# Zeroing the expert buffer ahead of the second max-row transfer instead of after it, in an attention and mixture-of-experts block

## The chip, the cores and the metric

The kernel runs on one core of a Trainium2 chip. Its metric is the device time of one execution in microseconds (us), and the number quoted is the median of several executions. TensorE (PE) multiplies matrices into PSUM, VectorE (DVE) reduces and subtracts, ScalarE (ACT) computes exponentials and copies PSUM to SBUF, GpSimd (POOL) masks and normalises, and SyncE (SP) issues nearly all transfers. A transfer (DMA) is put on a queue by the engine that issues it, and 16 DMA engines move its bytes.

## The reference

The input x has 8 batches of 512 tokens with 256 features. The kernel computes one pre-norm transformer layer:

```
n  = layernorm(x)
Q, K, V = n WQ^T, n WK^T, n WV^T          # 16 heads of 16
p  = softmax(Q K^T / 4, causal)
x1 = x + (p V) WO^T
m  = layernorm(x1)
shared = silu(m A^T) * (m B^T) C^T * sigmoid(m g^T)      # width 704
top 2 of 16 experts by softmax(m G^T), weights normalised to 1
out = x1 + shared + sum over the two experts of weight * (silu(m E1) * (m E2)) E3
```

All of it is in 32-bit floats. Products that must be exact are done as three matmuls of split operands (high by high, high by low, low by high).

## The kernel before, in words

There are two programs, one after the other: attention with the gate (`build_attention`), and the shared and expert layers (`build_ffn`). The change is in the first.

Attention is a software pipeline over the 8 batches. What PE does is written out by hand in the list `TURN` (lines 58 to 69): one turn holds steps of several batches side by side, and PE, ACT and DVE run through the same list in order. POOL and SP have loops of their own over the turns (`it` from 0 to 8). An engine waits only on semaphores, and its own instructions run in order, so that whatever stands behind a waiting instruction waits too.

The 16 heads are two units of 8 (`u` 0 and 1). For each batch and unit:

- `Q` and `K` are projected, split and written to DRAM by SP (`stack_out_of_sbuf`, line 293, six transfers of 256 KB), and read back in another layout (`stack_back`, line 302, two of 1024 KB). The tiles that they land in are `q_st` and `k_st`; for one of the two buffers these are views of `stacks`, and the trace then names them `stacks`.
- `max` steps: PE computes scores with the queries as rows, DVE reduces them to the negative maximum of every query (line 607). DVE's work here needs both stacks.
- `mT`: PE transposes the maxima to rows (line 747), ACT copies them to `max_rows_of` (line 530), and SP copies them into one row of each half of the query stack: `max_rows` (line 311, two transfers of 8 KB at line 315, semaphore `max_row_in[u]`). Through this row the matmul itself subtracts the maximum.
- `S` steps: PE computes the scores again with the keys as rows (line 728), and the first step of each batch and unit waits for those two transfers (line 721). ACT takes the exponentials (line 544), POOL masks the diagonal blocks (line 425), and `PV` multiplies with the values (line 739).

In a turn `it`, `mT` of unit 1 stands at line 67 of the list (`("mT", 0, 1)`), and the first `S` step of unit 1 (`("S", 0, 1, 0, 0)`) ten entries behind it, nearly at the end of the turn. The last steps of the batch are finished in the next turn.

SP's turn is the function `body` (line 332). In order it issues: the load of a later batch of x, the load of x for the residual, the writes of `Q` and `K` of unit 0 of the next batch, the max rows of unit 0, the read back of these stacks, the writes and the read back of unit 1 of the next batch, the write of x1 of the batch before (line 357, it waits for the last `O` step), the max rows of unit 1 (line 362, waits for `mT`), and the write of the normalised x1 (line 368). Last in each turn come the zeros (lines 369 and 370): `zero_rows(n)` (line 318) writes 512 KB of zeros from the tile `zeros` to `xg_dram`, the buffer in which the second program gathers the rows of each expert. There are 20 such writes, three in each of the turns 0 to 5 and two in turn 6. Nothing in attention reads `xg_dram`; SP waits for all 20 at the end of the first program (line 389).

Of the kernel before, what the change touches and what calls it, by code (L numbers as in the profile page):

```python
# [181 lines left out]
def build_attention(nc, ctx, ident, stacks, projected, w_lo, x, wq, wk, wv, wo, gates, shared_up, shared_down, logits_all, top, index,  # L182
# [89 lines left out]
    ZERO_DMAS = MOE_TILES // 4  # L272

    def stacks_ready(b):
        return 16 * READS_U * (b + 1)
# [15 lines left out]
    @block.sync  # L291
    def _(sp):
        def stack_out_of_sbuf(b, u):
            sp.wait_ge(freed["dve"], plan.freed("K", (b, u))[1])
            if b:
                sp.wait_ge(stack_in[u], stacks_ready(b - 1))
            for op, parts in enumerate((Q_PARTS, K_PARTS)):
                rows = qk_dram[u, op].rearrange("(hd n) s t -> hd s n t", n=PARTS)
                for n, part in enumerate(parts):
                    sp.dma_start(rows[:, :, n, :], qk_sb[u][:, op, part].bitcast(f32)).then_inc(stack_out, 16)  # L300

        def stack_back(b, u):
            sp.wait_ge(stack_out, 16 * WRITES_U * (UNITS * b + u + 1))
            if b == 0 and u == 0:
                sp.wait_ge(const_rows_out, 32 * UNITS)
            if b >= 2:
                sp.wait_ge(scores_ready, GROUPS * PAIRS * (UNITS * (b - 2) + u + 1))
            for op, dst in enumerate((q_st[u][b % 2], k_st[u][b % 2])):
                sp.dma_start(dst[:, :, :].bitcast(f32), qk_dram[u, op]).then_inc(stack_in[u], 16)

        def max_rows(b, u):
            sp.wait_ge(freed["act"], plan.freed("mT", (b, u))[1])
            for half in range(HALVES):
                row = half * ROWS + PART_M
                sp.dma_start(q_st[u][b % 2][row:row + 1].bitcast(f32).rearrange("o s t -> o (s t)"),
                             max_row[u][half * SLOTS_U:(half + 1) * SLOTS_U, :].bitcast(f32)).then_inc(max_row_in[u], 16)

        def zero_rows(n):
            if n == 0:
                sp.wait_ge(zeros_made, 1)  # L320
            sp.dma_start(xg_dram[n * 4:(n + 1) * 4].rearrange("t p d -> p t d"), zeros[:, :].unsqueeze(1).to_broadcast([P, 4, D])).then_inc(zero_rows_out, 16)

        def shared_weights(n):
            src, hi, _ = chunks[n]
            if n == 0:
                sp.wait_ge(scores_ready, GROUPS * PAIRS * UNITS * (B - 1))
                sp.wait_ge(stack_out, 16 * WRITES_U * UNITS * B)
            if n >= 2:
                sp.wait_ge(shared_lo, n - 1)
            sp.dma_start(stage[:, n % 2, 0:src.shape[1]], src).then_inc(shared_in[n % 2], 16)  # L330

        def body(it):
            before, this, after = it >= 1, it < B, it + 1 < B
            if it + 2 < B:
                sp.wait_ge(xn_done, it + 2)
                sp.dma_start(xb[:, :, :], x_v[it + 2]).then_inc(x_in, 16)
            if before:
                if it >= 2:
                    sp.wait_ge(x1_out, 16 * (it - 1))
                    sp.wait_ge(xn2_done, it - 1)  # L340
                sp.dma_start(x1[:, :, :], x_v[it - 1]).then_inc(xres_in, 16)
            if after:
                stack_out_of_sbuf(it + 1, 0)
            if this:
                max_rows(it, 0)
            if it == B - 1:
                shared_weights(0)
                shared_weights(1)
                sp.wait_ge(xn2_out, 16)
                sp.dma_start(xn_f, xn2_v[0]).then_inc(first_in, 16)  # L350
            if after:
                stack_back(it + 1, 0)
                stack_out_of_sbuf(it + 1, 1)
                stack_back(it + 1, 1)
            if before:
                sp.wait_ge(freed["dve"], plan.freed("O", (it - 1, 1))[1])
                sp.dma_start(x1_v[it - 1], x1[:, :, :]).then_inc(x1_out, 16)
            if it == B - 1:
                shared_weights(2)
                shared_weights(3)  # L360
            if this:
                max_rows(it, 1)
            if it == B:
                shared_weights(4)
                shared_weights(5)
            if before:
                sp.wait_ge(xn2_done, it)
                sp.dma_start(xn2_v[it - 1], xn2[:, :, :]).then_inc(xn2_out, 16)
            for n in range(it * 3, min(it * 3 + 3, ZERO_DMAS)):
                zero_rows(n)  # L370

        sp.dma_start(xb[:, :, :], x_v[0]).then_inc(x_in, 16)
        for n, w in enumerate((wq, wk, wv, wo)):
            sp.dma_start(wstage[:, n], w).then_inc(weights_in[n], 16)
        sp.dma_start(gates_sb[:, :, :], gates).then_inc(gates_in, 16)
        sp.wait_ge(rows_made, 2)
        for u in range(UNITS):
            for op in range(2):
                sp.dma_start(qk_dram[u, op].rearrange("(hd n) s t -> n hd (s t)", n=PARTS)[PART_M], const_rows[:, op]).then_inc(const_rows_out, 16)
        sp.wait_ge(xn_done, 1)  # L380
        sp.dma_start(xb[:, :, :], x_v[1]).then_inc(x_in, 16)
        for u in range(UNITS):
            stack_out_of_sbuf(0, u)
            stack_back(0, u)
        for it in range(B + 1):
            body(it)
        sp.wait_ge(x1_out, 16 * B)
        sp.wait_ge(xn2_out, 16 * B)
        sp.wait_ge(zero_rows_out, 16 * ZERO_DMAS)
        sp.wait_ge(first_in, 16)  # L390
# [1202 lines left out]
```

## Time and profile before

| | |
|---|---|
| median of 3 executions | 818.95 us (818.8 to 822.21) |
| the profiled execution | 818.8 us |
| its span, first to last instruction | 817.1 us |
| granted TensorE clock, mean | 0.948 of full |
| PE busy | 723.2 us (89%) |
| PE weight loads busy | 568.4 us (70%) |
| DVE busy | 523.0 us (64%) |
| ACT busy | 400.3 us (49%) |
| POOL busy | 360.7 us (44%) |
| the zeros: writes, size, median from issue to landing | 20, 512 KB, 4.7 us |

Busy shares are over the whole span, of which attention is the first 459 us. PE's busy time is modelled from matmuls that overlap, so it tells where PE has work, not that it is at its peak. The profile also cuts the span in 40 equal slices and gives PE's busy tenths, the granted clock (9 is nine tenths or more) and the transfer rate for each:

```
PE   1479899999999999999986797989599999999997
PEclk9779999999999999999988598999799999999999
DMA  5657568386766838467221407777645545468763
```

A slice is 20.4 us. The turns of attention, some 48 to 50 us each, lie in slices 3 to 22.

### The profile page before, as it was taken

How to read it: one execution, taken by the hardware profiler on the slowest of the kernel's cores; microseconds unless marked ns; L12 is line 12 of the kernel's file. 1: busy time of each engine (PE TensorE's matmuls, PEld its weight loads, DVE VectorE, ACT ScalarE, POOL GpSimd, SP SyncE). 2: the span in 40 equal slices, each digit the busy share in tenths (PEclk: the TensorE clock that was granted, in tenths of full speed). 3: DMA queues.
4: the chain of work that ended last, by engine and by line, in shares of the span. 5: the costliest groups of instructions: out<-in, count | busy, mean ns of one | idle time of the engine just before them, and what ended most of it. 6: DMA issues, size and time to landing. Idle time of an engine off the chain costs nothing. (4 is left out here: it accounts for less than half of the span.)

```text
span 817.1 us, 17080 instructions
## 1 busy us (share of the span) xinstructions
PE 723.2 (89%) x5970; PEld 568.4 (70%) x5971; DVE 523.0 (64%) x1158; ACT 400.3 (49%) x777; POOL 360.7 (44%) x664
## 2 busy tenths in 40 slices
PE   1479899999999999999986797989599999999997
PEld 1356576676767667576653585878598999888886
DVE  6276687877878868787822385554454454466667
ACT  3116655566665656657563232343265665533222
POOL 5303637284572926636382207757300000077771
PEclk9779999999999999999988598999799999999999
DMA  5657568386766838467221407777645545468763
GB/s 155 237 218 263 182 238 285 139 279 205 255 213 238 262 125 308 160 234 231 88 89 30 139 8 264 234 242 276 213 132 178 181 153 180 130 212 275 242 202 128
DMA packets 102503, 159.72 MB, mean 195 GB/s; under 512 B 7712, under 2 KB 78368, under 8 KB 98208
## 3 DMA queue, kind: packets, MB, share of 16 engines
q1 hardware_dynamic: 96288, 141.99, 51.8%
q0 software_dynamic: 6144, 16.79, 6.1%
q8 instruction: 44, 0.72, 0.4%
q14 instruction: 27, 0.22, 0.1%
HBM read 86.66 MB, written 71.83 MB: 194 GB/s over the span
## 5 line engine op out<-in xcount | busy, mean ns | idle before, releaser
L607 DVE TENSOR_REDUCE neg_max<-ps_w 128x1 f32<-128x512 f32 (+3 forms) x352 | 201.1, 632 | 50.4 <-PE ps_w L712 50.3
L544 ACT ACTIVATE probs<-ps_w 128x512 f32<-128x512 f32 x320 | 164.1, 624 | 16.6 <-PE ps_w L728 16.3
L395 POOL TENSOR_TENSOR pool_scratch<-minus_half 1x1 f32<-1x1 f32 x190 | 35.0, 184 | 222.9 <-ACT probs L544 187.6
L1095 POOL DMA_INDIRECT ex<-yg_dram,slots x64 | 64.8, 1012 | 154.0 <-DMA yg_dram<-y 134.8
L425 POOL TENSOR_SCALAR_AFFINE_SELECT probs<-probs 128x256 f32<-128x256 f32 (+1 forms) x224 | 94.1, 431 | 0.0
L1083 POOL DMA_INDIRECT xg_dram<-srow,slots x64 | 66.8, 1044 | 53.4 <-DVE slots L1246 27.9
L739 PE MATMUL ps_w<-probs,v_aug 128*32 128x512 f32 (+3 forms) x1024 | 80.2, 456 | 2.6 <-POOL probs L425 2.6
L177 PE MATMUL ps_f<-stacks 128*128 128x512 f32 x176 | 73.2, 416 | 10.5 <-DVE xT_lo_f L1264 6.8
L1112 ACT ACTIVATE silu<-ps_f 128x512 f32<-128x512 f32 (+1 forms) x48 | 28.5, 594 | 104.5 <-PE ps_f L179 104.5
L179 PE MATMUL ps_f<-stacks 128*128 128x512 f32 x176 | 71.5, 406 | 0.0
L178 PE MATMUL ps_f<-xT_lo_f,stacks 128*128 128x512 f32 x176 | 71.4, 406 | 0.0
L1291 DVE TENSOR_TENSOR h<-ps_f,silu 128x512 f32<-128x512 f32 (+1 forms) x48 | 33.1, 690 | 48.0 <-ACT silu L1112 45.5
L739 PEld LDWEIGHTS ps_w<-probs,v_aug 128*32 128x32 f32 x1024 | 31.9, 113 | 44.7 <-issue 37.8
L552 ACT ACTIVATE o_raw<-ps_w 128x512 f32<-128x512 f32 x32 | 19.1, 598 | 81.8 <-PE ps_w L739 81.8
L177 PE MATMUL ps_f<-stacks,h_hi 128*128 128x256 f32 (+1 forms) x192 | 55.0, 286 | 1.0 <-DVE h_lo L1294 0.9
L712 PE MATMUL ps_w<-mask_rows,ident_rows 64*128 64x128 bf16 (+2 forms) x704 | 53.8, 231 | 0.0
L177 PE MATMUL ps_f<-ex,stacks 128*128 x160 | 48.4, 302 | 6.0 <-issue 4.3
L179 PE MATMUL ps_f<-stacks,h_lo 128*128 128x256 f32 (+1 forms) x192 | 53.5, 279 | 0.0
L178 PE MATMUL ps_f<-w_lo,h_hi 128*128 128x256 f32 (+1 forms) x192 | 53.5, 279 | 0.0
L704 PE MATMUL ps_w<-stacks 64*128 64x256 f32 (+3 forms) x256 | 41.8, 384 | 10.6 <-DMA stacks<-qk_dram 10.4
L177 PEld LDWEIGHTS ps_f<-stacks 128*128 128x128 f32 x176 | 34.6, 197 | 21.1 <-DVE xT_lo_f L1264 6.4
L1345 DVE TENSOR_TENSOR h<-ps_f,silu 128x256 f32<-128x256 f32 x40 | 17.0, 424 | 48.8 <-ACT silu L1140 48.8
(169 smaller groups left out, 1836.4 us busy)
## 6 DMA issues: line engine op xcount, KB each, us to landing
qk_dram<-projected SPq DMA_DIRECT2D x96, 256.0 KB, 3.4
stacks<-qk_dram SPq DMA_DIRECT2D x16, 1024.0 KB, 6.0
xg_dram<-zeros SPq DMA_DIRECT2D x20, 512.0 KB, 4.7
srow<-xg_dram SPq DMA_DIRECT2D x40, 256.0 KB, 2.8
q_st<-qk_dram SPq DMA_DIRECT2D x8, 1024.0 KB, 4.8
k_st<-qk_dram SPq DMA_DIRECT2D x8, 1024.0 KB, 8.0
projected<-experts SPq DMA_DIRECT2D x16, 384.0 KB, 5.1
yg_dram<-projected SPq DMA_DIRECT2D x20, 256.0 KB, 2.2
```

The lines of the kernel that those rows point to most:

```text
L177: pe.matmul(out, s_hi, m_hi, start=start, stop=False)
L178: pe.matmul(out, s_hi, m_lo, start=False, stop=False)
L179: return pe.matmul(out, s_lo, m_hi, start=False, stop=stop)
L395: ticks = Ticks(pool, pool_ticks, lambda: pool.tensor_tensor(out=pool_scratch[:, 0:1], in0=minus_half[0:1, 0:1], in1=minus_half[0:1, 0:1], ...
L425: masked = pool.affine_select(out=diagonal, in_=diagonal, compare_op=ALU.is_ge, fill=0.0, base=0, pattern=[[0, number], [1, P]], channel_m ...
L544: act.activation(probs[:, g, p * PAIR + half * BANK:p * PAIR + (half + 1) * BANK], ps_w[:, plan.bank(kind, which, half), :], ACT.Exp).then ...
L607: dve.tensor_reduce(out=neg_max[u][:, qt, first:first + len(heads)], in_=bank[:, 0:len(heads) * width].rearrange("p (h n) -> p h n", h=len ...
L704: pe.matmul(outs[half][:, i * width:(i + 1) * width], q_st[u][b % 2][rows, slot, qt * P:(qt + 1) * P], k_st[u][b % 2][rows, slot, 0:width] ...
L712: made = pe.matmul(blocks, ident_rows[rows, part, :], mask_rows[rows, part, first:P].unsqueeze(1).to_broadcast([ROWS, len(heads), P - first]),
L739: made = pe.matmul(out[hh * STRIP:(hh + 1) * STRIP, kt * P:S], v_aug[b % 2][:, kt, group * GH + hh, :], probs[:, g, pair * PAIR + col:pair ...
L1083: pool.indirect_dma_start(out=xg_rows, out_offset=bass.IndirectOffsetOnAxis(ap=slots[:, c, n:n + 1], axis=0), in_=srow[:, b % 2, t, :], in ...
L1095: pool.indirect_dma_start(out=back[:, m, c, :], out_offset=None, in_=yg_rows, in_offset=bass.IndirectOffsetOnAxis(ap=slots[:, c, m:m + 1], ...
```

## The change

The loop that issues the zeros is moved from the end of SP's turn to the place right behind the write of x1. It now stands ahead of the wait for the max rows of unit 1 and of their two transfers, ahead of the write of the normalised x1, and in the last turns ahead of the loads of shared weights (though in turns 7 and 8 the loop is empty). In turn 0, which has no write of x1, it stands right behind the read back of unit 1. The count, the size and the division over the turns stay. No other engine's program changes.

```
--- before.py
+++ after.py
@@ -355,6 +355,8 @@
             if before:
                 sp.wait_ge(freed["dve"], plan.freed("O", (it - 1, 1))[1])
                 sp.dma_start(x1_v[it - 1], x1[:, :, :]).then_inc(x1_out, 16)
+            for n in range(it * 3, min(it * 3 + 3, ZERO_DMAS)):
+                zero_rows(n)
             if it == B - 1:
                 shared_weights(2)
                 shared_weights(3)
@@ -366,8 +368,6 @@
             if before:
                 sp.wait_ge(xn2_done, it)
                 sp.dma_start(xn2_v[it - 1], xn2[:, :, :]).then_inc(xn2_out, 16)
-            for n in range(it * 3, min(it * 3 + 3, ZERO_DMAS)):
-                zero_rows(n)
```

## Rows read from the trace of the kernel before

**Rows 1.** PE's longest waits, 84 to 378 us: waited for, total, times, longest.
```profile
PE ps_w L177 <- DVE xT_lo L587: 10.5, 6, 1.8
PE ps_w L728 <- DVE neg_max L607: 0.6, 2, 0.5
```

**Rows 2.** Windows between first scores of unit 1: length, PE, PEld, DVE, ACT, POOL, PEclk, DMA.
```profile
84.47:133.29 48.82, 46.18 (x473) 31.81 (x474) 38.02 (x83) 29.88 (x59) 28.29 (x66) 1.00 0.63 220
133.29:183.01 49.72, 47.87 (x487) 33.46 (x484) 38.52 (x94) 30.21 (x59) 27.25 (x65) 0.97 0.65 224
183.01:231.33 48.32, 46.48 (x487) 32.68 (x484) 38.42 (x94) 30.11 (x59) 27.23 (x65) 1.00 0.66 230
231.33:279.68 48.35, 46.40 (x486) 32.60 (x484) 38.42 (x94) 30.10 (x59) 27.24 (x65) 1.00 0.66 230
279.68:329.50 49.82, 47.98 (x488) 33.71 (x484) 38.52 (x94) 30.22 (x59) 27.24 (x65) 0.97 0.65 223
329.50:377.74 48.24, 46.38 (x486) 32.60 (x484) 36.85 (x85) 30.10 (x59) 24.00 (x59) 1.00 0.65 219
```

**Rows 3.** Timeline of SP's issues: start, duration, line, what, count.
```profile
77.02 0.43 SPq L309 DMA_DIRECT2D k_st<-qk_dram  x1
81.70 1.31 SPq L315 DMA_DIRECT2D stacks<-max_rows_of  x2
...
123.58 0.43 SPq L357 DMA_DIRECT2D x_dram<-x  x1
...
171.75 0.43 SPq L309 DMA_DIRECT2D k_st<-qk_dram  x1
172.22 0.48 SPq L357 DMA_DIRECT2D x_dram<-x  x1
179.82 1.31 SPq L315 DMA_DIRECT2D stacks<-max_rows_of  x2
181.18 0.44 SPq L368 DMA_DIRECT2D xn_dram<-xn  x1
181.66 2.97 SPq L321 DMA_DIRECT2D xg_dram<-zeros  x3
...
367.31 0.43 SPq L357 DMA_DIRECT2D x_dram<-x  x1
...
394.56 1.20 SPq L315 DMA_DIRECT2D q_st<-max_rows_of  x2
```

**Rows 4.** Timeline of PE: start, duration, line; in brackets idle before, and releaser.
```profile
60.77 0.60 PE L747 MATMUL ps_w<-ident,neg_max 128*8 128x128 f32 x4 [2.77 <-DVE neg_max L607]
...
91.46 0.50 PE L177 MATMUL ps_w<-xT_hi,w_hi 128*128 128x512 f32 x1 [1.57 <-DVE xT_lo L587]
...
189.51 0.50 PE L177 MATMUL ps_w<-xT_hi,w_hi 128*128 128x512 f32 x1 [1.77 <-DVE xT_lo L587]
...
397.18 0.50 PE L728 MATMUL ps_w<-q_st,k_st 64*128 64x512 f32 x2 [0.30 <-DMA q_st<-max_rows_of]
```

**Rows 5.** DMA issues by line: count, KB each, median us from issue to landing.
```profile
k_st<-qk_dram SPq DMA_DIRECT2D x8, 1024.0 KB, 8.0
...
x_dram<-x SPq DMA_DIRECT2D x8, 512.0 KB, 8.8
xn_dram<-xn SPq DMA_DIRECT2D x8, 512.0 KB, 3.2
...
probs<-wo SPq DMA_DIRECT2D x1, 256.0 KB, 4.6
...
gates_sb<-gates SPq DMA_DIRECT2D x1, 17.0 KB, 4.3
```

**Rows 6.** Windows of single stretches: columns as in rows 2.
```profile
181.00:182.00 1.00, 1.00 (x16) 0.39 (x12) 0.90 (x3) 0.00 (x0) 0.92 (x3) 1.00 0.06 14
182.20:189.30 7.10, 5.54 (x68) 4.27 (x59) 5.73 (x14) 5.60 (x11) 6.81 (x14) 1.00 0.99 315
62.70:65.70 3.00, 3.00 (x14) 1.86 (x14) 1.56 (x4) 0.60 (x1) 0.00 (x0) 0.50 0.40 82
```

**Rows 7.** The tile k_st in turn 0, issued at 77.02: its time to landing.
```profile
DMA to landing us min/median/max: 7.0/7.0/7.0
```

More of the change, by code:

```diff
@@ L357, in body @@
                 sp.dma_start(x1_v[it - 1], x1[:, :, :]).then_inc(x1_out, 16)
+            for n in range(it * 3, min(it * 3 + 3, ZERO_DMAS)):
+                zero_rows(n)
             if it == B - 1:
@@ L368, in body @@
                 sp.dma_start(xn2_v[it - 1], xn2[:, :, :]).then_inc(xn2_out, 16)
-            for n in range(it * 3, min(it * 3 + 3, ZERO_DMAS)):
-                zero_rows(n)
         sp.dma_start(xb[:, :, :], x_v[0]).then_inc(x_in, 16)
```

## The prediction

> **What bounds the kernel now.** I read the page's busy shares first, then cut attention into its turns: each costs 48.2 to 49.8 us, of which PE is busy 46.2 to 48.0 and the next engine, DVE, 36.9 to 38.5 [rows 2]. Then I asked what PE waits for there: between 84 and 378 us its longest wait by total is for DVE's lower half of the transposed x, six times at most 1.8 us, the next comes to 0.6 us in all [rows 1], and no transfer is among them. So in the steady turns PE sets the time. Anything that makes PE idle in a turn is paid almost in full, and anything that only moves bytes elsewhere gains nothing unless PE waited for them.
>
> The windows are cut at the moment at which PE starts the first scores of unit 1, the step that needs the two small max-row transfers. That is the place the change comes near. The timeline of SP shows turn 2: the last read back is issued at 171.75, the write of x1 at 172.22, then nothing until the max rows are ready at 179.82, then the write of the normalised x1 at 181.18 and the three zeros at 181.66 [rows 3]. PE starts the scores at 183.01 [rows 2], 3.2 us after the first max-row issue. On an empty queue the same pair took 2.6 us: issued at 394.56 and PE released by it at 397.18 [rows 3, 4]. So the present slack of this transfer is about 0.6 us. It is the tightest hand-over of the turn, though it does not show as a wait.
>
> **Is the queue in order?** This decides everything. The write of x1 (512 KB) takes 8.8 us to land, the write of the normalised x1, of the same size, 3.2 us [rows 5]. The first stands behind the two 1024 KB read backs, the second behind almost nothing: in 181 to 182 us the DMA engines are 6% busy [rows 6]. At the start of the kernel the gates, 17 KB, take 4.3 us behind five larger loads, nearly the 4.6 of the 256 KB load right ahead of them [rows 5]. A transfer fifteen times smaller did not overtake. In turn 0 the last read back is issued at 77.02 and lands 7.0 later, at 84.0 [rows 3, 7], and the max rows, issued at 81.70, have released PE at 84.47 [rows 2, 3], at most 0.45 us behind it. That fits a queue in which the small pair goes last, and I take 0.4 us for this tail. Its bounds are 0 and 0.9: in turn 1 the write of x1 lands at 123.58 + 8.8 = 132.4, and PE starts at 133.29 [rows 2, 3, 5].
>
> The Trainium skill, "DMA: Bandwidth & Descriptors", section on queues, rings and completion order, says that each DMA engine takes its descriptors in ring order, but that completion is not first in, first out for the whole issuing engine: a small transfer that uses few of the 16 engines waits only for those. By the first half the max rows wait for the zeros, by the second they could be through earlier. The trace can't separate the engines here, but the stretch with the zeros shows all of them 99% busy [rows 6], so that no engine would be free early. This is the partial case among the rivals.
>
> **The change part by part.**
>
> Removed: the three zeros from the stretch 182.2 to 189.3. Nobody waits for what stood behind them (the two loads of x): no wait of PE for a transfer is among its waits of any size [rows 1]. The gain is 0; the faster rival below bounds it.
>
> Added: the same three writes 9 us earlier. SP issues them in 2.97 us [rows 3], from 172.7 to 175.7, while it has nothing to do until 179.82. The issue itself costs nothing; it would have to take more than 7.1 us to hold back the max rows. The wait for the tile of zeros is long over by turn 0. The write of the normalised x1 also moves behind them in the queue, and its buffer is free again only when it has landed; the next writer of it comes most of a turn later, so I put 0 (0 to 1 us).
>
> Moved: the max rows now stand behind 1.57 MB more. The stretch 182.2 to 189.3 holds the normalised x1 and the zeros at 315 GB/s and 99% busy [rows 6]. 1.573 MB at 315 GB/s are 5.0 us. So the max rows land at (landing of x1) + 5.0 + 0.4:
>
> - turn 0: 84.0 + 5.4 = 89.4 instead of 84.47: 4.9 us
> - turn 1: x1 issued at 123.58, + 8.8 = 132.4, + 5.4 = 137.8 instead of 133.29: 4.5 us
> - turn 2: 172.22 + 8.8 = 181.0, + 5.4 = 186.4 instead of 183.01: 3.4 us
> - turns 3 to 5 repeat turn 2, as their lengths say [rows 2]: 3 x 3.4 = 10.2 us
> - turn 6, with two zeros: 367.31 + 8.8 + 3.3 + 0.4 = 379.8 instead of 377.74: 2.1 us
>
> The sum is 25.1 us of PE standing still (starts from rows 2, issues from rows 3, landings from rows 5 and 7). Queued behind the waiting score step on PE are the second score step, the gate logits, the last max steps of the turn and then the whole next turn; ACT's exponentials wait for the scores, and its copy of the transposed x stands behind them, so that the 1.77 us wait that follows [rows 4] is shifted, not filled. DVE and POOL can work off some of theirs, but PE doesn't wait for them. Bounds: the fastest that the rows show is the write of x1 behind k_st, which lands at 171.75 + 8.0 = 179.75, and x1 at 181.0 [rows 3, 5], 1.3 us for 512 KB. Three zeros at that take 3.9 us, and with a tail of 0 the sum is 25.1 - 7.3 - 2.8 = 15.0. With a tail of 0.9 it is 28.6.
>
> **The clock.** A standing PE loses its clock. After the one gap of 2.77 us at 60.77 [rows 4] the granted clock was 0.50 in 62.7 to 65.7 [rows 6], the lower of the two levels, 1.2 instead of 2.4 GHz. After the 1.77 us gaps it fell in two of the six turns: those with 0.97 in the windows took 49.72 and 49.82, the full ones 48.32 and 48.35 [rows 2], so one fall costs 1.4 to 1.5 us. In turns 0 to 5 the new gap is 3.4 us or more, longer than the one that was followed by a fall; in turn 6 it isn't. That is six falls where there were two: 4 x 1.45 = 5.8 us. Bounds: none more (0), or one at the stall and one at the later gap of each turn, 12 x 1.45 = 17.4 us.
>
> Together 25.1 + 5.8 = 30.9 us. The profiled execution took 818.8 us, which is also the lowest of the three and 0.15 under the median, so 818.8 + 30.9 = 849.7, rounded to 850. Attention's end moves by this, and the second program starts later by as much with nothing changed in it.
>
> **The rivals.**
>
> 1. *The small transfer passes the large ones*, because requests of different transfers are served side by side. For it: 8 KB touch few engines, and the 8 KB pairs always landed in time. Against it: the gates and turn 0 above. The max rows would land as now, PE would not wait, and the time is 819 (818 to 821).
> 2. *It passes in part*: the engines that carry the 8 KB are through sooner, or the zeros go faster than 315 GB/s. With half of each stall (12.5 us) and no more falls of the clock the time is 831.
> 3. *The other side: the early zeros make the turn faster.* They now run beside the transfers from 172.7 on instead of beside the copies that end in the 1.77 us wait. At 91.46, where the zeros of turn 0 have just ended, the wait was 1.57 instead of 1.77 [rows 4]. If the 0.2 us are contention, the six waits [rows 1] get 1.2 us back, and if the two falls of the clock go with them (2.9 us), the time is 818.8 - 4.1 = 814.7. It decides only if the max rows still land by 183.01, that is, if rival 1 holds as well.
> 4. *The clock goes down twice a turn*: 818.8 + 25.1 + 17.4 = 861.3. It is the upper end of my case, not another mechanism.
>
> **How the numbers follow.** In-order queue with full stalls 0.80 (its own range 834 to 862), partial passing 0.07, passing with no change 0.10, faster 0.03. A change of 0.5% (4.1 us) is about what a measurement of this kernel can tell from none. Slower by more than that: 0.80 + 0.07 = 0.87; same 0.10; faster 0.03. The range 832 to 862 leaves out rivals 1 and 3, most of 2 and a little at the top.
>
> **What would show it.** Right: in the chain and the waits of the changed kernel PE's line 728 waits for the transfer of max_rows_of seven times, for 2 to 5 us, 20 us or more in total, longest in turn 0; the interval between the score starts grows from 48 to over 51 us; the DMA engines stay busy until 186 us in turn 2 and the max rows land right behind; more stretches at 0.50. SP's three issues are over well ahead of the max rows' wait. Wrong: PE never waits at 728, or waits under 1 us while the engines are full, which would mean that small transfers overtake; or it waits as forecast and the turn is not longer, which would mean that PE's busy time had slack that I don't see. If SP's issues stretch to the landing of the read backs, the mechanism is the queue's depth and not its order.

## The result and the profile after

The changed kernel takes 848.39 us (median of 4, 847.53 to 850.78) against 818.88 for the kernel before beside it: ratio 1.0358, 95% interval 1.0321 to 1.0395, so 3.6% slower. The profiled execution took 845.39 us with a span of 843.7, that is 26.6 more than the span before. It was the quickest of five, so its trace shows some 3 us less than the medians, which are 29.5 apart.

The page first. PE's busy time has grown by 12 us and its share has fallen from 89 to 87%, and the mean granted clock is 0.932 instead of 0.948:

```profile
PE 735.6 (87%) x5970; PEld 579.9 (69%) x5971; DVE 524.6 (62%) x1158; ACT 401.8 (48%) x777; POOL 359.5 (43%) x664
...
PEclk9779898998999989999997778999989999999999
```

More busy time with the same instructions is a sign of a slower clock, not of more work. Then PE's waits between 84 and 410 us, the stretch that answers to [rows 1]. The list had no transfer in it before, and now two lines name the two small transfers of unit 1's max rows, from here on the pair:

```profile
PE ps_w L728 <- DMA stacks<-max_rows_of: 10.1, 3, 4.9
PE ps_w L177 <- DVE xT_lo L587: 9.5, 6, 1.8
PE ps_w L728 <- DMA q_st<-max_rows_of: 6.0, 3, 3.0
PE ps_w L728 <- DVE neg_max L607: 0.6, 1, 0.6
```

The windows between the first scores of unit 1 (columns as in [rows 2]) show what a turn costs now:

```profile
90.42:142.40 51.98, 47.32 (x473) 33.06 (x473) 37.55 (x81) 30.27 (x58) 27.23 (x64) 0.96 0.61 213
142.40:196.76 54.36, 49.49 (x481) 35.01 (x481) 38.64 (x94) 30.42 (x58) 27.27 (x65) 0.94 0.60 206
196.76:249.42 52.66, 49.70 (x481) 35.18 (x482) 38.63 (x94) 30.42 (x58) 25.54 (x63) 0.94 0.58 206
249.42:301.24 51.82, 48.12 (x480) 34.08 (x481) 38.64 (x94) 30.42 (x58) 27.89 (x66) 0.97 0.62 215
301.24:353.89 52.65, 49.45 (x480) 35.07 (x481) 38.73 (x94) 30.52 (x58) 27.01 (x64) 0.94 0.60 211
353.89:402.93 49.04, 46.57 (x481) 32.73 (x481) 36.43 (x85) 30.11 (x58) 22.14 (x58) 1.00 0.59 208
```

The six together are 312.5 us, where [rows 2] gives 293.3. Two things are in them: the waits, and clocks of 0.94 to 0.97 in five of the six windows, where [rows 2] has 1.00 in four of six. Turn 2 shows both. SP's timeline (as [rows 3]) and PE's:

```profile
182.34 1.66 SPq L357 DMA_DIRECT2D x_dram<-x  x1
184.04 3.86 SPq L321 DMA_DIRECT2D xg_dram<-zeros  x3
190.19 1.41 SPq L315 DMA_DIRECT2D stacks<-max_rows_of  x2
191.64 0.80 SPq L370 DMA_DIRECT2D xn_dram<-xn  x1
```

```profile
196.76 1.22 PE L728 MATMUL ps_w<-stacks 64*128 64x512 f32 x4 [3.22 <-DMA stacks<-max_rows_of]
```

The third zero write of this turn, by its own line, and then two windows of the same turn:

```profile
L321 SPq DMA_DIRECT2D xg_dram<-zeros x1: 2008/2008/2008, 185.9 to 185.9; - x1
...
DMA to landing us min/median/max: 10.8/10.8/10.8
```

```profile
190.00:196.70 6.70, 3.54 (x45) 1.92 (x45) 4.07 (x9) 0.76 (x2) 6.41 (x8) 1.00 1.03 362
197.00:203.00 6.00, 6.00 (x36) 4.72 (x37) 2.11 (x5) 3.51 (x7) 1.68 (x7) 0.50 0.54 179
```

The last zero lands at 185.9 + 10.8 = 196.7, and PE is released at 196.76. In the stretch up to it, 190.0 to 196.7, the DMA engines are full (362 GB/s; the share of 1.03 is to be read as all of the time). For the six us after the wait the clock is 0.50, half of 2.4 GHz. SP was not late: its issues were over at 187.9, and the maxima were ready at 190.19.

### The profile page after: what moved, and what is told of

Read it like the earlier page. It is cut to its first block and busy times, and to the rows that moved or that the text cites. A ratio compares the mean times of both kernels' runs of the same rounds, so it can differ in the third digit from the quotient of the medians.

```text
span 843.7 us, 17080 instructions
## 1 busy us (share of the span) xinstructions
PE 735.6 (87%) x5970; PEld 579.9 (69%) x5971; DVE 524.6 (62%) x1158; ACT 401.8 (48%) x777; POOL 359.5 (43%) x664
## 5 line engine op out<-in xcount | busy, mean ns | idle before, releaser
L177 PE MATMUL ps_f<-stacks 128*128 128x512 f32 x176 | 73.3, 416 | 10.3 <-DVE xT_lo_f L1264 6.8
L712 PE MATMUL ps_w<-mask_rows,ident_rows 64*128 64x128 bf16 (+2 forms) x704 | 55.5, 237 | 0.0
L728 PE MATMUL ps_w<-stacks 64*128 64x512 f32 (+3 forms) x256 | 37.5, 381 | 12.1 <-DMA stacks<-max_rows_of 10.1
## 6 DMA issues: line engine op xcount, KB each, us to landing
xg_dram<-zeros SPq DMA_DIRECT2D x20, 512.0 KB, 10.8
```

Of the source, the lines that this page charges most:

```text
L177: pe.matmul(out, s_hi, m_hi, start=start, stop=False)
L712: made = pe.matmul(blocks, ident_rows[rows, part, :], mask_rows[rows, part, first:P].unsqueeze(1).to_broadcast([ROWS, len(heads), P - first]),
L728: made = pe.matmul(outs[half][:, col % BANK:col % BANK + width], k_st[u][b % 2][rows, slot, kt * P:(kt + 1) * P], q_st[u][b % 2][rows, slo ...
```

## The experiments

Medians and ratios are against executions of the kernel before beside each experiment. Theory Q was mine: the pair waits for all that SP has put on its queue before it.

**Zeros right behind the pair.** The loop moved two lines down.

```
             if this:
                 max_rows(it, 1)
+            for n in range(it * 3, min(it * 3 + 3, ZERO_DMAS)):
+                zero_rows(n)
```

> The three zero writes are issued right behind the max rows of unit 1 (and ahead of the normalised x1), so still earlier than before, but no longer ahead of the small pair. Theory Q (the small pair waits for everything that SP put on its queue before it): PE's first scores of unit 1 wait for no transfer, 817 to 822 us, no difference from before. Rival V (what counts is how many bytes are in flight beside the pair, not which was issued first): the zeros start within 1.5 us of the pair and share the 16 engines with it, the pair lands 1 to 2 us later, PE waits in each of seven turns, 825 to 832 us.

Measured: 818.65 us against 819.67, ratio 0.9973 (0.994 to 1.0007). In the trace of turn 2 the pair is issued at 180.42, the zeros right behind it, and PE starts at 183.61 without a wait:

```profile
180.42 1.31 SPq L315 DMA_DIRECT2D stacks<-max_rows_of  x2
181.77 2.09 SPq L321 DMA_DIRECT2D xg_dram<-zeros  x3
```

```profile
183.61 0.71 PE L728 MATMUL ps_w<-stacks 64*128 64x512 f32 x4
```

The same bytes within 1.4 us of the pair cost nothing, as long as they come behind it. What counts is what is ahead. Rival V falls.

**One and two zeros early.** The loop is split: the first 1 or 2 of a turn at the new place, the rest at the old.

```
+            for n in range(it * 3, min(it * 3 + 1, ZERO_DMAS)):      # or + 2
+                zero_rows(n)
...
-            for n in range(it * 3, min(it * 3 + 3, ZERO_DMAS)):
+            for n in range(it * 3 + 1, min(it * 3 + 3, ZERO_DMAS)):  # or + 2
```

> Of the zeros of a turn only the first stands at the new place, the other one or two at the old. Theory Q: in the changed kernel the scores of turns 1 to 5 start 12.9 to 14.4 us after the issue of x1's write, 9.3 of them until this has landed, so a zero write adds about 1.36 us (512 KB at the 385 GB/s of that stretch) and the tail some 0.2. With one zero the pair lands 9.3 + 1.4 + 0.2 = 10.9 us after the issue of x1, and before the change PE started 10.8 to 11.05 us after it in turns 2 to 5: a wait of 0 to 0.2 us there, about 1.2 in turn 1 and 1.4 in turn 0. Sum 3 to 4 us, 821 to 824 us. Rival V or any cost in proportion to the bytes moved: a third of 29.5 us, 829 us.

> Two zeros of a turn at the new place, the third at the old (turn 6 has both of its two at the new). Theory Q: the pair lands 12.3 us after the issue of x1: waits of 1.2 to 1.5 us in turns 2 to 5, about 2.5 in turn 1, 2.8 in turn 0, 1.8 in turn 6, sum 12 us; two to four more stretches of the half clock at 1.45 us or more, together 831 to 838 us. The step from one to two early zeros costs more than the step from none to one, since the first one fills the slack. A cost in proportion to the bytes: 838 to 839 us with equal steps of 10 us.

Measured: 823.68 us (ratio 1.005, 1.0017 to 1.0083) and 833.99 us (1.0197, 1.016 to 1.0234). With three it is 848.39. The steps are 4.0, 10.3 and some 14.4 us: not in proportion to the bytes, but growing. The first zero write fills the slack that the pair had. In the last step the waits grow by 8 us, from 8.1 to 16.1, and the clock falls more: between 84 and 410 us it is granted at 0.98, 0.96 and 0.95 with one, two and three early. PE's waits for the pair between 60 and 420 us, first with one early, then with two; 0.3 us of each belong to a wait at the end of attention that the kernel before has too [rows 4]:

```profile
PE ps_w L730 <- DMA stacks<-max_rows_of: 1.8, 2, 1.3
...
PE ps_w L730 <- DMA q_st<-max_rows_of: 0.3, 1, 0.3
```

```profile
PE ps_w L730 <- DMA stacks<-max_rows_of: 4.9, 3, 3.3
PE ps_w L730 <- DMA q_st<-max_rows_of: 3.5, 4, 1.9
```

With two early the waits are 8.1 us without those 0.3, not the 12 that were expected; the time lies in its range all the same.

**Bytes ahead, of whatever kind.** Two zeros early, but the write of x1 behind the pair.

```
             if before:
                 sp.wait_ge(freed["dve"], plan.freed("O", (it - 1, 1))[1])
-                sp.dma_start(x1_v[it - 1], x1[:, :, :]).then_inc(x1_out, 16)
+            for n in range(it * 3, min(it * 3 + 2, ZERO_DMAS)):
+                zero_rows(n)
...
                 max_rows(it, 1)
+            if before:
+                sp.dma_start(x1_v[it - 1], x1[:, :, :]).then_inc(x1_out, 16)
```

> Two zeros of a turn at the new place and the third at the old, as in the run with two early, but the write of x1 (512 KB as well) is issued behind the max rows instead of ahead of the zeros. Ahead of the pair then stand one 512 KB write more than before instead of two (in turn 0, which has no write of x1, two as before). If only the number of bytes ahead of the pair counts: as with one early zero, plus the second zero of turn 0 (1.4 us) : 822 to 827 us. If there is something about the zeros themselves (their repeated source, the buffer they go to): as with two early, 832 to 836 us.

Measured: 824.6 us, ratio 1.0057 (1.0026 to 1.0088), within the range of the count of bytes and far from 834. PE waits 3.4 us in turn 0, the one turn in which two writes more stand ahead, and 0.85 in turn 1; the rest of the 1.1 is again the wait at the end of attention:

```profile
PE ps_w L731 <- DMA stacks<-max_rows_of: 3.4, 1, 3.4
PE ps_w L731 <- DMA q_st<-max_rows_of: 1.1, 2, 0.8
```

**The pair on another queue.** The changed kernel, but ACT issues the pair of unit 1 after its copy.

```
                 act.activation(max_row[u][:, :], bank[0:HU, :], ACT.Copy).then_inc(freed["act"], 1)
+                if u == 1:
+                    act.wait_ge(freed["act"], plan.freed("mT", (b, u))[1])
+                    for half in range(HALVES):
+                        row = half * ROWS + PART_M
+                        act.dma_start(q_st[u][b % 2][row:row + 1]..., max_row[u][half * SLOTS_U:...]...).then_inc(max_row_in[u], 16)
...
-            if this:
-                max_rows(it, 1)
```

> All zeros at the new place, but the max rows of unit 1 are issued by ACT, on its own queue, right after its copy of them; SP's turn has only those of unit 0. Theory Q (order within SP's queue): the pair does not stand behind the zeros any more, PE does not wait for it, and ACT, which sat idle for 2.97 us at that place in turn 2, hides the two issues: 818 to 824 us. Rival E (the engines work off all queues in order of arrival, so that what is ahead of the pair on any queue delays it): the waits stay as in the changed kernel, 843 to 850 us. If the engines alternate between the queues the pair lands up to 1 us later than before, 819 to 826 us.

Measured: 852.87 us, ratio 1.0408 (1.0368 to 1.0448). Theory Q in its narrow form is wrong: a queue of its own does not let the pair through. The time is 2.9 us above the range for rival E, on its side. The timeline of turn 2 (SP, ACT and PE; the first line is the second and the third zero write) says what it waited for:

```profile
184.22 4.00 SPq L321 DMA_DIRECT2D xg_dram<-zeros  x2
188.26 2.09 SPq L368 DMA_DIRECT2D xn_dram<-xn  x1
190.27 1.62 ACTq L533 DMA_DIRECT2D stacks<-max_rows_of  x2
196.63 0.73 PE L732 MATMUL ps_w<-stacks 64*128 64x512 f32 x4 [3.02 <-DMA stacks<-max_rows_of]
```

The third zero write, issued at 186.2, took 10.5 us and landed at 196.7; the normalised x1, issued from 188.26 to 190.35, landed 9.7 after its start at 198.0. The pair came with the zeros and ahead of the normalised x1. So among queues it is about the order in which the writes had been issued: the pair passed the one whose issue was just ending, and in this turn none before that. SP no longer waited for the maxima in this kernel, so the normalised x1 also went out earlier.

The same with the zeros at their old place:

> The kernel before with the max rows of unit 1 issued by ACT; the zeros stand at the old place, but SP no longer waits for the max rows ahead of the normalised x1 and the zeros, so these go out as soon as the write of x1 is issued and the normalised x1 is there (before 178 us in turn 2), ahead of the pair in time though on another queue. With the pair on ACT's queue the changed kernel took 852.9, with its pair released only when the zeros were over. If arrival at the engines decides whatever the queue is: the waits are as long, 845 to 856 us. If the place in SP's queue decides: 819 to 824.

Measured: 858.47 us, ratio 1.0473 (1.0428 to 1.0517), 2.5 us above the range but on the side of arrival. Here the zeros stand at their old place in SP's program; SP merely runs ahead when it has no maxima to wait for, and in turn 2 issues the normalised x1 at 184.11 and the zeros from 184.52 to 188.03. The third zero write, by its own line, then the pair and PE:

```profile
L321 SPq DMA_DIRECT2D xg_dram<-zeros x1: 2024/2024/2024, 186.0 to 186.0; - x1
...
DMA to landing us min/median/max: 9.6/9.6/9.6
```

```profile
188.06 1.80 ACTq L533 DMA_DIRECT2D stacks<-max_rows_of  x2
194.25 0.73 PE L732 MATMUL ps_w<-stacks 64*128 64x512 f32 x4 [2.85 <-DMA stacks<-max_rows_of]
```

The third zero write lands at 186.0 + 9.6 = 195.6, and PE starts at 194.25: again the pair passed the last write and no more than that can be seen. PE waits 21.5 us for it in seven turns. Why this kernel takes 5.6 us more than the run before it was not taken apart.

The last of this kind: POOL issues the pair, at the start of its turn.

```
         for it in range(B + 1):
+            if it:
+                rows_from_here(it - 1, 1)      # waits for mT as max_rows does, then the two pool.dma_start
             if it + 1 < B:
                 norm_x(it + 1)
```

> The changed kernel with the max rows of unit 1 issued by POOL, whose queue is written by software, at the start of its turn, ahead of the normalisation of the next x. POOL is free for it when the maxima are ready (179.4 and 179.8 us in the kernel before) and spends 2 us or more on the issues, by which the next x comes later: up to 1.5 us a turn, 10 us in all. Theory E (the engines work off what arrived first, on whatever queue): PE's waits stay, and the delay of POOL lies inside them: 845 to 856 us. Rival G (SP and ACT share one generator of descriptors, and the pair stood in line there, not at the engines): the pair passes the zeros, PE waits under 1 us for it, 824 to 834 us.

Measured: 863.29 us, ratio 1.0527 (1.0484 to 1.0569). The waits stay, as theory E has it, and are even longer:

```profile
PE ps_w L735 <- DMA stacks<-max_rows_of: 14.5, 4, 4.1
PE ps_w L735 <- DMA q_st<-max_rows_of: 9.8, 3, 3.4
```

In turn 2 POOL issued the pair from 191.0, it took 5.6 and 6.0 us to land, and the third zero write landed at 186.1 + 10.7 = 196.8, the normalised x1 at 188.28 + 9.7 = 198.0, and PE started at 197.74. So here too the pair passed one write, the normalised x1, whose issue had ended at 190.41. A shared generator of descriptors for SP and ACT is not what held the pair. I had the time 7 us too low at the top: I took POOL's own delay as hidden in the wait, and did not count that the pair is issued later as well. How the 10 us over the run on ACT divide was not taken apart.

**The clock.** The changed kernel with eight matmuls ahead of the wait, whose result nothing reads.

```
             if g == 0 and p == 0:
+                if u == 1 and b < 7:
+                    for _ in range(8):
+                        pe.matmul(outs[0][:, :], w_hi[:, 0, 0, 0:P], xT_hi[:, 0, :], start=True, stop=True)
                 pe.wait_ge(max_row_in[u], rows_ready(b))
```

> The changed kernel with eight matmuls of 512 columns (some 1.9 us) that nobody reads put on PE right ahead of its wait for the max rows of unit 1, in turns 0 to 6. They write a bank that the scores then overwrite. Theory C (part of the 29.5 us is the clock, which falls because PE stands still at this wait): PE works through most of each wait, the stretches at 0.50 behind the waits go, the waits themselves get longer by as much as PE came earlier, since the transfers set their end (13.4 us after the issue of x1 instead of 10.8 to 11.05: 2.6 in turns 2 to 5, 4.3 in turn 1, 5 in turn 0, 1 to 2 in turn 6, sum about 21), and the time is 838 to 843 us. Rival (the stretches at half clock have another cause, or cost nothing since PE waits anyway): 847 to 852 us. The filler alone cannot gain, and where it is longer than the wait it costs up to 0.6 us a turn.

> Control for the filler: the kernel before with the eight filler matmuls of turns 0 to 6, where PE does not wait for the max rows. The filler is then on the path: 56 matmuls of 0.235 us are 13.2 us, less the slack of the pair it fills, 829 to 833 us. If it is nearly 819, PE had slack at this place that the waits of the changed kernel would have used too, and the account of the waits would be wrong.

Measured: 840.77 us for the changed kernel with the filler (ratio 1.027, 1.0197 to 1.0343) and 833.29 for the kernel before with it (1.0177, 1.0095 to 1.026). The second lies just above its range. The filler costs 13.5 us where PE does not wait, and gives back 7.6 where it does. The intervals are wide here: that of the changed kernel with the filler is 6 us to either side, so the 7.6 is known to its direction and not to the us. In the window 84 to 410 us the granted clock is 0.99 with the filler and 0.95 without; first the filler, then the changed kernel:

```profile
84.00:410.00 326.00, 309.29 (x3082) 214.65 (x3083) 240.09 (x581) 191.67 (x371) 171.28 (x408) 0.99 0.60 209
```

```profile
84.00:410.00 326.00, 298.85 (x2954) 210.88 (x2944) 236.11 (x558) 188.21 (x360) 165.82 (x393) 0.95 0.60 209
```

A wait that is filled with work that nobody needs is cheaper than the same wait idle. The changed kernel with the filler stays 21 us above the kernel before, since the waits themselves, idle or filled, remain.

**The zeros out of the turns.** Eight at the end of turn 6 and twelve at the end of turn 7.

```
+            for n in {6: range(0, 8), 7: range(8, ZERO_DMAS)}.get(it, ()):
+                zero_rows(n)
```

> No zeros in turns 0 to 5: eight at the end of turn 6, twelve at the end of turn 7, behind the normalised x1. Tells what the zeros cost at their old place. If nothing waited for them there: 817 to 821 us. If they slow the copies beside them (the 1.77 us wait, which is 1.57 where they are over): 1.2 us less, and up to 2.9 more if the two stretches at half clock go with it: 814 to 818 us. If the twelve at the end hold back the load for the residual or the end of attention: over 823 us.

Measured: 819.78 us, ratio 0.9989 (0.9948 to 1.0029). The zeros cost nothing at the old place. The wait for the lower half of the transposed x in turn 2 is unchanged without any zero beside it, and in turn 0 it is 1.57 us as before:

```profile
190.65 0.50 PE L177 MATMUL ps_w<-xT_hi,w_hi 128*128 128x512 f32 x1 [1.76 <-DVE xT_lo L587]
```

No version beats the kernel before by more than its interval.

## Why the prediction held, and which steps did not

**The mechanism.** 850 was forecast and 848.39 measured. PE's line 728 waits for the pair, the longest wait is in turn 0, and five of the six intervals grow to 51.8 us or more. Some of the signs named for being right came out smaller: six waits and not seven, of 1.3 to 4.9 us and not 2 to 5, and 16.1 us in all and not 20 or more. That the pair would land behind the zeros and that PE would pay it is shown by the runs with none, one, two and three zeros ahead, and by the one with the zeros right behind the pair. The reading that made it forecastable was [rows 3] beside [rows 5 and 7]: a landing time that grows with what was issued before. The tightest hand-over of the turn had no line of its own in the list of waits.

**The waits were mis-sized, 25.1 us forecast and 16.1 measured.** Turns 0 and 2 came out as forecast (4.9 and 3.2 us against 4.9 and 3.4). Turn 1 was 1.5 us shorter, turns 3 to 5 were 1.3, 2.0 and 1.7 instead of 3.4, and in turn 6 PE waited 0.6 us for DVE and not for the pair, where 2.1 were forecast. SP's timeline and PE's for turns 3 to 5 tell why:

```profile
236.41 0.43 SPq L357 DMA_DIRECT2D x_dram<-x  x1
287.84 0.43 SPq L357 DMA_DIRECT2D x_dram<-x  x1
340.95 0.43 SPq L357 DMA_DIRECT2D x_dram<-x  x1
```

```profile
249.42 0.74 PE L728 MATMUL ps_w<-q_st,k_st 64*128 64x512 f32 x4 [1.31 <-DMA q_st<-max_rows_of]
301.24 0.73 PE L728 MATMUL ps_w<-stacks 64*128 64x512 f32 x4 [1.96 <-DMA stacks<-max_rows_of]
353.89 0.73 PE L728 MATMUL ps_w<-q_st,k_st 64*128 64x512 f32 x4 [1.71 <-DMA q_st<-max_rows_of]
```

The forecast was that the pair lets PE go 14.2 us after the issue of x1's write, and that PE is there after 10.8. In these turns it was let go after 12.9 to 13.4 us, and was there after 11.2 to 11.7. Of the 5.2 us that these three turns fell short of the forecast, the first makes 3.2 and the second 2.0. In turn 1 it is nearly all the second: PE was there 11.0 us after the issue, against 9.7 in the kernel before.

*The zeros were faster than I took them.* I took 5.4 us from x1's landing to PE's start: 5.0 for three zeros, at the 315 GB/s of [rows 6], and 0.4 for the tail. It was 4.6 us in turns 1 and 2 (in turn 2 from 182.34 + 9.8 = 192.1 to 196.76) and 3.9 to 4.1 in turns 3 to 5, where x1 landed 9.0 to 9.3 us after its issue. The stretch in [rows 6] began almost empty and ended in the loads of x; that its mean was low for this reason is likely, not tested.

*The clock and the waits were added as if they were independent.* With the filler, where the clock is kept through most turns, PE reached this place 10.4 to 11.0 us after the issue of x1's write in turns 2 to 5, as in the kernel before (10.8 to 11.05), and 9.75 us after it in turn 1. Without the filler PE came after 11.2 to 11.7 in turns 2 to 5 and after 11.0 in turn 1: where the clock fell, PE came later and waited less.

The run with the filler also parts the total: with the clock kept, the change costs 840.8 - 819.7 = 21.0 us, and the falls cost 7.6 more. The profiled execution gives a like share to the falls: PE starts the scores of turn 6 25.2 us later than before (402.93 against 377.74), 16.1 of it waits and 1.2 a later start ahead of the first changed turn, which leaves 7.9. The forecast had 25.1 and 5.8. The first was too high and the second, by these two estimates, too low. That the total came within 2 us of the measurement is in part luck, because these errors have opposite signs.

**The falls.** Six were forecast, one in each of turns 0 to 5. The clock fell in turn 0 already during the wait, and behind the waits of turns 1 to 4, but not behind that of turn 5 (1.71 us). It was at 0.50 again from 405 to 408 us, in turn 6; the kernel before has such a stretch from 407 to 410. A wait of 1.31 us (turn 3) was followed by a fall too, so the 2.77 us by which I judged was no safe rule. One price of 1.45 us for each fall was too simple: the stretches in turns 0, 1, 2 and 4 lasted 6.5 to 7 us, where those of the kernel before were 3.3. The turn that began with the short fall (249.42, at half clock for 3.4 us) took 51.82 us, of which 1.96 were wait, so 1.5 more than the full ones of [rows 2]; the one at 196.76, by the same sum, 3.0 more.

**Edits costed at nothing.** SP's issues of the zeros took 3.5 to 5.4 us instead of 2.97, with more ahead of them, and still ended before the maxima were ready (187.9 and 190.19 in turn 2). The later write of the normalised x1 held nobody up: neither PE's list of waits nor POOL's has a line for it. Both steps held.

**Rival 1** (the small transfer passes) is refuted: it doesn't pass on its own queue, and on ACT's and POOL's it passes only the last of the writes ahead of it. **Rival 2** (in part, because it uses few engines): on SP's queue PE started within 0.1 us of the landing of the last zero write in turn 2, so nothing was saved by it. That the zeros go faster than 315 GB/s, the other half of this rival, did happen, as said above, though not to half of each wait. The Trainium skill, "DMA: Bandwidth & Descriptors", the section on queues, rings and completion order, has each DMA engine change between queues packet by packet; in the runs with the pair on ACT's and on POOL's queue it gained no more than the one last write (PE at 194.25 with that write landing at 195.6, and at 197.74 with 198.0), and 6.2 and 6.7 us from the pair's issue to PE's start remained. The same section says that a completion is counted only after every earlier write of that engine, across its queues; that agrees with 196.63 and 196.7 in the run on ACT's queue, though no run tells this cause from plain service in order of arrival, and why the last write was passed stays open. **Rival 3** (faster) was refuted in its premise: without zeros the wait in turn 2 is 1.76 us and in turn 0 1.57, the same as with them, so the 0.2 us that turn 0 was shorter had nothing to do with them. **Rival 4**, two falls a turn, did not happen; its 861 was too high.

## What to carry to other kernels

Before a transfer that nobody waits for is moved to an earlier, idle place of the issuing engine, look for the next transfer that somebody does wait for: its landing shifts by the time of the bytes now ahead of it, and what exceeds its slack is waited for; being only 8 KB did not save it here. The slack stands in no list of waits; take it from the issue to the start of the consumer, and compare with the same hand-over on an empty queue. A second queue did not help here, and a kernel that lets the issuing engine run ahead can put bulk in front of an urgent transfer though the line of the bulk is not moved.

## What the runs showed that was not expected

- The max-row pair on ACT's queue, at otherwise the old order, took 858.47 us: worse than the change under study. SP's wait for the maxima had been what kept the zeros back.
- POOL's queue was no way past either: 5.6 to 6.0 us from issue to landing for 8 KB while the engines were full.
- Eight useless matmuls ahead of each wait took 7.6 us off the changed kernel.
